# VectorE takes three units' exponentials in place of one, GpSimd takes five roots, and the jobs between are dealt anew

### What is the reference?

```python
x = x + attn(_layernorm(x))
x = x + ffn(_layernorm(x))

def _layernorm(x, axis=-1, eps=1e-05):
    m = jnp.mean(x, axis=axis, keepdims=True)
    v = jnp.var(x, axis=axis, keepdims=True)
    return (x - m) / jnp.sqrt(v + eps)

# attn, q and k rotated, 16 heads of width 8
scores = jnp.einsum('bhqd,bhkd->bhqk', q, k) * scale
scores = jnp.where(causal, scores, jnp.finfo(scores.dtype).min)
attn = jax.nn.softmax(scores, axis=-1)
out = jnp.einsum('bhqk,bhkd->bhqd', attn, v)
```

### What does the change do?

VectorE makes the exponentials of three units: that of the last group of the fourth stretch, as before, and one each in the third and fourth group of the fifth stretch. Five of the inverse roots of the layer norms (the last preparation's and those of the first four finishes) are computed on GpSimd with a power, in place of a first guess and seven steps of refinement on VectorE. The code could also move whole rows to GpSimd, but that list is empty. The jobs of stretches four to six get other places, and so do the nine passes. GpSimd's loop now visits jobs at every unit.

```diff
@@ -117,6 +117,8 @@
 
 GROUPS_BY_DVE = {
     (3, 3): 2,
+    (4, 3): 2,
+    (4, 2): 2,
 }
 
 
@@ -167,10 +169,14 @@
 BUFFER = {u: n % NPB for n, u in enumerate(UNITS_BY_ACT)}
 LAST_IN_BUFFER = {u: UNITS_BY_ACT[n - NPB] for n, u in enumerate(UNITS_BY_ACT) if n >= NPB}
 PASS_TABLE = {
-    (3, 3): (0, 0, 1, 3, 8, 9, 10, 10, 10),
+    (3, 3): (0, 0, 3, 3, 4, 5, 6, 6, 6),
+    (4, 3): (1, 3, 3, 5, 5, 6, 11, 12, 12),
+    (4, 2): (0, 2, 4, 4, 6, 6, 6, 11, 15),
 }
 AFTER_TABLE = {
-    (3, 3): 16,
+    (3, 3): 15,
+    (4, 3): 16,
+    (4, 2): 16,
 }
 VALUES_OF_DVE_AFTER = {u: AFTER_TABLE[UNITS[u]["i"], UNITS[u]["g"]] for u in UNITS_BY_DVE}
 PASS_PLACES = {u: PASS_TABLE[UNITS[u]["i"], UNITS[u]["g"]] for u in UNITS_BY_DVE}
@@ -256,6 +262,7 @@
 WARM_KEYS = 0
 WARM_UNITS = ()
 ROWS_BY_POOL = 2
+ROWS_BY_GPSIMD = ()
 
 
 FINISH_CUTS = (5, 7)
@@ -271,9 +278,9 @@
     (0, 0, 2, 2, 2),
     (0, 1, 1, 3, 6, 6, 7, 11, 15, 15),
     (6, 9, 10, 11, 12, 18, 22, 23, 25, 30, 34, 37, 40),
-    (0, 0, 0, 8, 11, 17, 26, 34, 34, 34, 35, 37, 40, 45, 47, 53, 53, 53, 57, 59, 62, 65, 68, 72, 73, 78, 83, 83, 83),
-    (5, 9, 10, 17, 18, 25, 31, 35, 41, 42, 45, 46, 51),
-    (0, 5, 13, 13, 13, 21, 21, 28, 28, 35, 35, 37, 45, 46, 51, 53, 55),
+    (2, 5, 6, 8, 11, 17, 20, 24, 34, 35, 35, 40, 40, 42, 47, 48, 51, 55, 55, 57, 65, 65, 68, 72, 72, 78, 86, 87, 87),
+    (5, 9, 11, 17, 19, 25, 31, 35, 38, 46, 46, 49, 54),
+    (2, 5, 7, 14, 15, 22, 23, 29, 29, 30, 32, 37, 39, 40, 45, 51, 55),
 )
 
 
 
...
+ROOT_OF = {("L2", c): ("L1", c) for c in range(NPREP) if c > 3} | {("M2", c): ("M1", c) for c in range(NFINISH)}
+ROOTS = [job for job in JOBS if job in ROOT_OF]
...
+            def root_or_rows(name, c):
+
+                nt = FINISHES[c][1] if name in FINISH else TC
+                if (name, c) in ROOT_OF:
+                    pool.wait_ge(moments_made, MOMENTS.index(ROOT_OF[name, c]) + 1)
+                    v = var[:, 0, 0:nt]
+                    then(nc.gpsimd.tensor_scalar(v, mv[:, 0, 0:nt, 1], EPS, None, ALU.add))
+                    nc.gpsimd.tensor_tensor(rstd[:, 0, 0:nt], v, minus_half[:, 0:nt], ALU.pow).then_inc(roots_made, 1)
...
+                for n in JOBS_AT.get(u, ()):
+                    root_or_rows(*JOBS[n])
...
-                elif name == "L2":
+                elif name == "L2" and (name, c) not in ROOT_OF:
+                    dve.wait_ge(moments_made, MOMENTS.index(("L1", c)) + 1)
                     inverse_sqrt(then, 0, TC)
-                elif name == "L3":
+                elif name == "L3" and (name, c) not in ROWS_BY_GPSIMD:
+                    if ("L2", c) in ROOT_OF:
+                        dve.wait_ge(roots_made, ROOTS.index(("L2", c)) + 1)
                     rows(PREPS[c][0], TC, xn[:, chunk(c) % 2])
...
                 elif name == "M1":
-                    spread(t0, 0, nt)
-                elif name == "M2":
-                    inverse_sqrt(then, 0, nt)
-                elif name == "M3":
+                    spread(t0, 0, nt, moments_made)
+                elif name == "M3" and (name, c) not in ROWS_BY_GPSIMD:
+                    dve.wait_ge(roots_made, ROOTS.index(("M2", c)) + 1)
                     rows(t0, nt, ln[:, :, :])
```

More of the change, by code:

```diff
@@ L319 @@
 PRODUCTS_AT, PRODUCTS = products()
+MOMENTS = [(name, c) for name, c in JOBS if name in ("L1", "M1")]
+ROOT_OF = {("L2", c): ("L1", c) for c in range(NPREP) if c > 3} | {("M2", c): ("M1", c) for c in range(NFINISH)}
+ROOTS = [job for job in JOBS if job in ROOT_OF]
+ROW_JOBS_BY_POOL = [job for job in JOBS if job in ROWS_BY_GPSIMD]
 COPIES_AT = dict(zip(ACT_PLACES, READ_BY_ACT[1:]))
@@ L329, in awaited @@
     before = [other for other in PRODUCTS[:PRODUCTS.index(job)] if SPARE_BANK.get(other) == mine]
-    needs = before[-1:] + ([(INPUT_OF[name], c)] if name in INPUT_OF else [])
+    needs = before[-1:] + ([(INPUT_OF[name], c)] if name in INPUT_OF and (INPUT_OF[name], c) not in ROWS_BY_GPSIMD else [])
     return max((JOB[need] for need in needs if need in JOB), default=None)
@@ L493, in build @@
         y_ready = sem("y_ready")
+        moments_made = sem("moments_made")
+        roots_made = sem("roots_made")
+        rows_made = sem("rows_made")
         end_turned = sem("end_turned")
@@ L759, in _ @@
                                     ALU.subtract).then_inc(query_parts, 1)
+            def root_or_rows(name, c):
[5 more added lines that the diff above has]
+                    nc.gpsimd.tensor_tensor(rstd[:, 0, 0:nt], v, minus_half[:, 0:nt], ALU.pow).then_inc(roots_made, 1)
+                elif (name, c) in ROWS_BY_GPSIMD:
+                    pool.wait_ge(roots_made, ROOTS.index((name[0] + "2", c)) + 1)
+                    first = (FINISHES if name == "M3" else PREPS)[c][0]
+                    if name == "M3" and c:
+                        pool.wait_ge(job_full, FULL["X", c - 1])
+                    if name == "L3" and c > 3:
+                        pool.wait_ge(job_full, FULL["T", c - 1])
+                    for t in range(nt):
+                        dst = ln[:, t, :] if name == "M3" else xn[:, chunk(c) % 2, t, :]
+                        ins = normal_row(nc.gpsimd, dst, 0, t, first + t)
+                    ins.then_inc(rows_made, 1)
             for u, unit in enumerate(UNITS):
@@ L775, in _ @@
                         nc.gpsimd.dma_start(key_slot(r, 1), parts[:, 0, part, local(1)]).then_inc(keys_by_pool[1], 16)
[L776 to L790, removed]
+                if unit["diagonal"]:
+                    pool.wait_ge(exp_ready, EXPS_THROUGH[u])
+                    buf = probabilities(u)
+                    if unit["kind"] in ("mid", "wide"):
+                        edges = [buf.rearrange("p (h q) -> p h q", h=4)[:, :, 0:P]]
+                    elif unit["kind"] == "half":
+                        edges = [buf[:, e * CH:e * CH + 2 * P].rearrange("p (h q) -> p h q", h=2) for e in range(2)]
+                    else:
+                        heads = buf.rearrange("p (h q) -> p h q", h=2)
+                        edges = [heads[:, :, place:place + P] for _, _, _, place in pieces(unit["kind"])]
+                    for edge in edges:
+                        ins = nc.gpsimd.affine_select(out=edge, in_=edge, compare_op=ALU.is_ge, fill=0.0, base=0,
+                                                      pattern=[[0, edge.shape[1]], [1, P]], channel_multiplier=-1)
+                    ins.then_inc(masked, 1)
+                for n in JOBS_AT.get(u, ()):
+                    root_or_rows(*JOBS[n])
             pool.wait_ge(end_squared, END_TILES)
@@ L1050, in take @@
                     by_tile = product[:, 0:nt * P].rearrange("p (t d) -> p t d", t=nt)
+                if name in ("L1", "M1"):
+                    finished = sum(job in ROW_JOBS_BY_POOL for job in JOBS[:n])
+                    if finished:
+                        dve.wait_ge(rows_made, finished)
                 if name == "L1":
                     dve.wait_ge(x_in[chunk(c)], 16)
-                    spread(PREPS[c][0], 0, TC)
+                    spread(PREPS[c][0], 0, TC, moments_made)
                 elif name == "QK":
                     second_queries_and_keys()
-                elif name == "L2":
+                elif name == "L2" and (name, c) not in ROOT_OF:
+                    dve.wait_ge(moments_made, MOMENTS.index(("L1", c)) + 1)
                     inverse_sqrt(then, 0, TC)
-                elif name == "L3":
+                elif name == "L3" and (name, c) not in ROWS_BY_GPSIMD:
+                    if ("L2", c) in ROOT_OF:
+                        dve.wait_ge(roots_made, ROOTS.index(("L2", c)) + 1)
                     rows(PREPS[c][0], TC, xn[:, chunk(c) % 2])
@@ L1440, in job @@
                         pe.wait_ge(second_rows, TC)
+                    if ("L3", c) in ROWS_BY_GPSIMD:
+                        pe.wait_ge(rows_made, ROW_JOBS_BY_POOL.index(("L3", c)) + 1)
                     for t in range(TC):
@@ L1453, in job @@
                 elif name == "X":
+                    if ("M3", c) in ROWS_BY_GPSIMD:
+                        pe.wait_ge(rows_made, ROW_JOBS_BY_POOL.index(("M3", c)) + 1)
                     for t in range(nt):
```

### What does the profiler show before the change?

How to read it: one execution, slowest core, us unless ns; L and a number is a source line. 1 busy time by engine, 2 the same in 40 slices (tenths; PEclk the granted TensorE clock), 3 DMA queues, 4 the chain that set the end, 5 groups by cost and what they waited for, 6 DMA issues and landing times.

```text
span 290.2 us, 7549 instructions
## 1 busy us (share of the span) xinstructions
PE 275.2 (95%) x3009; PEld 105.9 (37%) x3011; DVE 148.8 (51%) x415; ACT 270.0 (93%) x313; POOL 68.3 (24%) x142
## 2 busy tenths in 40 slices
PE   7978989999999999999999999999999999999996
PEld 3744332222132222132234334454344445434454
DVE  6876957686142376534367976410621612515114
ACT  8778899899999999999998999999999999999952
POOL 3646465423404013030040040201103010103003
PEclk9999999999999999999999999999999999999999
DMA  6444443004520000000000540001000001000000
GB/s 197 123 108 105 127 112 112 2 1 110 151 68 2 5 0 2 0 2 0 2 0 2 162 130 3 2 3 38 0 3 3 2 2 36 2 2 2 21 0 18
DMA packets 15832, 12.08 MB, mean 42 GB/s; under 512 B 2145, under 2 KB 14802, under 8 KB 15794
## 3 DMA queue, kind: packets, MB, share of 16 engines
q1 hardware_dynamic: 15026, 10.90, 13.5%
q0 software_dynamic: 192, 0.39, 0.5%
q10 hardware_dynamic: 576, 0.26, 0.3%
HBM read 4.21 MB, written 1.05 MB: 18 GB/s over the span
## 4 chain that ended last, share of the span: by engine, by line
PE 50%; ACT 26%; issue 15%; DVE 7%; ACTq 0%; DVEq 0%
ACT pbuf L874 25%; PE po L1388 23%; PE ps L1360 14%; PE ps L1528 2%; PE pm L1404 1%; PE pm L1398 1%; PE pm L1458 1%; PE pm L1410 1%; PE pm L1466 1%; PE ps L1404 1%; DVE rest L973 1%; PE pm L1452 1%; DVE rot L980 1%; DVE xn L573 1%; PE pm L1462 1%
## 5 line engine op out<-in xcount | busy, mean ns | idle before, releaser
L874 ACT ACTIVATE pbuf<-ps 128x1024 f32<-128x1024 f32 (+1 forms) x279 | 252.6, 1077 | 6.7 <-PE ps L1360 5.7
L1388 PE MATMUL po<-pbuf,va 128*9 128x256 f32 (+3 forms) x1792 | 143.4, 425 | 0.8 <-DVE oq L953 0.5
L1360 PE MATMUL ps<-qst,kst 64*128 64x256 bf16 (+3 forms) x892 | 96.4, 297 | 6.2 <-ACT pbuf L874 2.7
L788 POOL TENSOR_SCALAR_AFFINE_SELECT pbuf<-pbuf 128x256 f32<-128x256 f32 (+1 forms) x104 | 49.5, 500 | 190.0 <-ACT pbuf L874 188.1
L1360 PEld LDWEIGHTS ps<-qst,kst 64*128 64x128 bf16 x892 | 30.7, 94 | 104.4 <-ACT pbuf L874 78.6
L1388 PEld LDWEIGHTS po<-pbuf,va 128*9 128x9 f32 x1792 | 35.3, 89 | 54.4 <-issue 31.7
L953 DVE STREAM_TRANSPOSE oq<-po 128x256 f32<-128x256 f32 (+1 forms) x24 | 12.9, 539 | 54.4 <-PE po L1388 54.1
L973 DVE TENSOR_TENSOR rest<-pm,sinT 32x512 f32<-32x512 f32 x16 | 11.0, 687 | 0.3
L1103 DVE TENSOR_TENSOR lg<-pm,rbias 128x24 f32<-128x24 f32 (+1 forms) x4 | 0.7, 180 | 15.1 <-PE pm L1458 15.1
L1404 PE MATMUL ps<-xnT,wqkv 128*128 128x256 f32 (+1 forms) x24 | 7.9, 458 | 0.0
L1121 DVE TENSOR_TENSOR xs<-pm,xs 128x512 f32<-128x512 f32 (+1 forms) x4 | 2.5, 624 | 10.5 <-PE pm L1466 10.5
(11 more groups left out here) (193 smaller groups left out, 209.2 us busy)
## 6 DMA issues: line engine op xcount, KB each, us to landing
qst<-parts SPq DMA_DIRECT2D x18, 128.0 KB, 2.5
kst<-parts SPq DMA_DIRECT2D x18, 128.0 KB, 2.7
xs<-x_dram SPq DMA_DIRECT2D x4, 256.0 KB, 3.5
cosT<-rope_c_dram SPq DMA_DIRECT2D x3, 256.0 KB, 3.9
sinT<-rope_s_dram SPq DMA_DIRECT2D x3, 256.0 KB, 4.2
out_dram<-xs SPq DMA_DIRECT2D x3, 256.0 KB, 2.3
kst<-parts SPq DMA_DIRECT2D x8, 64.0 KB, 2.2
qst<-parts SPq DMA_DIRECT2D x7, 64.0 KB, 2.4
```

The costliest lines, as they stand in the source:

```text
L788: ins = nc.gpsimd.affine_select(out=edge, in_=edge, compare_op=ALU.is_ge, fill=0.0, base=0, pattern=[[0, edge.shape[1]], [1, P]], channel_ ...
L874: nc.scalar.activation(probs[:, :, 0:width], ps[:, SLOT[u], :, 0:width], ACT.Exp, scale=SCALE).then_inc(exp_ready, 1)
L1360: ins = nc.tensor.matmul(ps[:, SLOT[u], e, place:place + n], side(kst, e)[:, g * 2 + pair, key:key + P], side(qst, e)[:, g * 2 + pair, q:q ...
L1388: ins = nc.tensor.matmul(po[32 * j:32 * j + DH + 1, output(i, g, q0, n)], va[:, kt, g * GH + j, :], probabilities(u)[:, at:at + n], start= ...
```

### How long did it take before?

| | before |
|---|---|
| time, median of 3 runs | 292.51 us (292.24 to 292.63) |
| time of the profiled execution | 292.11 us |
| its span | 290.2 us |
| TensorE busy | 275.2 us (95%) |
| ScalarE busy | 270.0 us (93%) |
| VectorE busy | 148.8 us (51%) |
| GpSimd busy | 68.3 us (24%) |
| exponentials on ScalarE (line 874) | 279, 252.6 us |
| values' matmuls (line 1388) | 1792, 143.4 us |
| scores' matmuls (line 1360) | 892, 96.4 us |
| granted TensorE clock | 0.998 |

### What was expected?

ScalarE was taken to bound the kernel where the change acts. 292.5 - 1.9 (two exponentials) + 0.4 (0.2 per new unit) = 291.0 us; closer passes and better places made it 290.8, between 289.7 and 292.4.

### Did it help?

Change in run time: +0.54%.

The kernel after the change takes 293.95 us (293.75 to 294.24, 3 runs) against 292.51 us before. The ratio is 1.0054, with a 95% interval of 1.0034 to 1.0074: it is slower by 1.4 us. The profiled execution took 293.95 us, its span is 292.1 us.

A forecast was written before the change was run, and what follows sets the result against it.

The forecast's parts named there:

- ScalarE bounds the stretch, and an exponential takes it 0.95 us: From 195 to 210 us ScalarE is busy 14.81 of 15.00 us; each exponential given up is worth up to 0.95 us.
- less 0.2 us: Taken off at each new unit, because ScalarE had idled 0.27 and 0.96 us for scores around VectorE's existing unit.
- 0.83 us of TensorE a unit: TensorE's real need where the change acts: 0.61 us of scores and 1.05 us of values for two units.
- Nine passes of at most 1.23 us a unit fit, since VectorE is a third busy over some 60 us: On VectorE, added passes take at most 11 us a unit, 22 us in some 60 us about a third busy.
- The passes may hold up transposes and products, so that TensorE waits and then ScalarE, and it ends at 293.5 us: Rival: up to three passes in a row delay TensorE, then ScalarE, several times about 0.5 us; slower by over 0.2%: 0.13.
- The new slots are read at once: At the new units VectorE should read the scores' slot at once, with no output transpose ahead of the first pass.
- The jobs dealt anew cost nothing: Nothing was taken off for the jobs' new places; closer passes and better places together gave a small gain, 291.0 to 290.8.
- The roots save nothing on the path and make room: Five roots, about 2 us each, moved from VectorE to GpSimd: no gain on the path, but room for the passes.

### Why was the prediction wrong?

The prediction was 290.8 us, a gain of 1.7; the change cost 1.4 us. **The main cause of the loss: the two new units stand so close that their eighteen passes fill VectorE, and what queues behind the passes stops ScalarE and TensorE.** (A unit is 128 x 1024 scores, whose exponentials VectorE makes in nine passes.) VectorE is busy 27.1 of the 29 us from 197 to 226 us. With fourteen of these passes left out, and both units still off ScalarE, the ratio to before was 1.0007 (0.9987 to 1.0028) and not 1.0054 (1.0034 to 1.0074), and the exponentials ended 1.1 us earlier. With only one of the two units on VectorE the ratio was 1.0005 (0.9985 to 1.0025) or 1.0033 (1.0016 to 1.0051). Two more reasons keep the kernel from any gain even then. The new order of the jobs costs about 1 us, nearly as much as the full queue, and a unit taken off ScalarE is worth far less than its exponential. The parts, each from one trace of a kernel, as the time from the wait that all kernels have at 160 us to the end of the last exponential:

| part | us |
|---|---|
| the new order of the jobs, with the roots, no new unit | +0.98 |
| the third group's unit alone | -0.36 |
| the fourth group's unit alone | -0.09 |
| both together beyond these (1.65 - 0.98 + 0.36 + 0.09) | +1.12 |
| the change | +1.65 |

The +1.12 us is a remainder, and another run bears it out: taking the passes out of the change gives 1.65 - 0.55 = 1.10 us. That run holds what the passes of each unit cost by itself too; without passes the two units are worth 0.98 - 0.55 = 0.43 us together, and one by one with passes 0.45 us, so by itself neither unit's passes cost much. One trace in eight was 0.5 us off in a part in which all kernels agree, so 0.36 and 0.09 us, taken one by one, are not sure; that the two are worth some 0.4 us together, and not 1.7, rests on three traces besides that without new units. From the forecast of -1.7 us to the +1.65 us measured it is 3.35 us: 1.25 because the two units gave 0.45 us and not 1.7, 1.12 for the full queue, 0.98 for the new order.

Step by step:

- *ScalarE bounds the stretch, and an exponential takes it 0.95 us.* Nearly right; four take 3.77 us and three 2.86, so one more costs 0.91. The step from there, that each one taken off is worth about that much, less 0.2 us, failed. One unit was worth 0.36 us and the other 0.09. I had read 0.83 us of TensorE a unit as room. But the unit's work for TensorE stays, and ScalarE no longer covers it. At the first new unit ScalarE waited 0.50 us at once: TensorE had made two units' scores at 196.85 us and then 1.05 us of values, so that the next scores began at 198.37 us, and only three slots of scores lie between the engines. At the second, 16 units later and with the passes taken out, TensorE had the late values to do among two other products and brought scores every 1.10 to 1.31 us.
- *Nine passes of at most 1.23 us a unit fit, since VectorE is a third busy over some 60 us.* This is the step that failed most plainly. The price of a pass was about right (0.69 to 1.31 us, some 10 us a unit), the window was wrong: the tables put all eighteen between 197.6 and 225.6 us. In the 29 us around them the jobs took 8.57 us before (6.70 us in the new order without new units), and the passes come on top. I had the tables in the diff and averaged over the wrong stretch.
- *The passes may hold up transposes and products, so that TensorE waits and then ScalarE, and it ends at 293.5 us.* I had this as the strongest way to the other side and gave slower 0.13. It is what happened, at other places: the second new slot was read late, so TensorE's next scores waited 0.30 us and ScalarE 0.47 us at 212.89 us; the router's product ended at 219.49 us and its logits stood behind a pass until 220.09 us; and TensorE waited 0.80 us for the last pass at 225.61 us. ScalarE's wait of 0.78 us for the logits at 221 us isn't the passes' alone, as it was 0.78 us without either new unit too, where the product came later.
- *The new slots are read at once.* True for the first. The second was read at 211.19 us, right behind the ninth pass of the first; TensorE had begun its scores 1.75 us before, at 209.44 us. With the first unit given back VectorE stood idle for 4.42 us ahead of it and read it 0.65 us after TensorE began.
- *The jobs dealt anew cost nothing.* This failed too: they cost 0.98 us by the trace, with the roots and the new places of the old unit's passes; the timed ratio of that run, 1.0014 (0.9992 to 1.0036), doesn't tell it from zero. Of this, 0.73 us came back when two products were moved one unit earlier, to units at which no block of values is due. Up to 0.34 us of that can be a step of VectorE on the logits that took 0.52 us beside a mask of GpSimd, and 0.18 us where none ran. The other 0.25 us is left open.
- *The roots save nothing on the path and make room.* No run speaks against it: with the roots on GpSimd, no new unit and those two products moved, the ratio was 1.0006 (0.9985 to 1.0028). In the change VectorE waits three times for a root of GpSimd, 6.4 us in all, at 138.94, 172.44 and 253.83 us, and no wait of ScalarE follows within 5 us. A root alone was not moved back.

A rule on reading TensorE bears on the first point; its busy time and its spans both hid how little it could still take. By the Trainium skill, Perfetto Trace Analysis, Identifying the Most-Contended Engine, the busy share of matmuls isn't a good measure of how near TensorE is to its peak, and the share of the peak rate that its matmuls reach and the busy share of weight loads are to be read. The trace agrees on the first half: TensorE showed 14.87 of 15.00 us busy in a stretch in which ScalarE set the pace. On the second half it asks for care: the weight loads show 36% of the span, and yet ScalarE waited 7.5 us in all for scores.

### What carries over to other kernels?

Work moved off the busiest engine is worth only what its supplier can follow with: look at the pace of the supplier, unit by unit, at the very place, and at where the moved unit's later work will land. Sum the load of the engine that takes the work over the stretch in which the tables put it, not over a phase; where it comes near full, everything in its queue can be late. In queues of fixed order one place matters: here a short product behind a block of values stood 1.05 us behind the scores that it could have followed, and moving two such products one unit earlier gave back 0.73 us.

### What did the runs show of the hardware?

GpSimd got slower while VectorE made its passes. The small masks of GpSimd from 197 to 226 us, first before, then after, then with the passes taken out:

```profile
L788 POOL TENSOR_SCALAR_AFFINE_SELECT pbuf<-pbuf 128x256 f32<-128x256 f32 x5 | 1.9, 408 | 0.0
```

```profile
L821 POOL TENSOR_SCALAR_AFFINE_SELECT pbuf<-pbuf 128x256 f32<-128x256 f32 x5 | 5.6, 1132 | 1.1 <-ACT pbuf L909 1.1
```

```profile
L821 POOL TENSOR_SCALAR_AFFINE_SELECT pbuf<-pbuf 128x256 f32<-128x256 f32 x6 | 2.9, 508 | 0.5 <-ACT pbuf L909 0.3
```

A mask of 128 x 256 takes 1132 ns in the mean in place of 408, and an addition of 128 x 128 takes 938 in place of 460; without the passes they take 508 and 450. The two masks of 128 x 512 in the same stretch did not change (637, 638 and 638 ns). The Trainium skill, GPSIMD Engine Reference, Specifications, says that GpSimd shares its interfaces to SBUF with VectorE and contends with VectorE's instructions of two SBUF inputs, or in a two-port mode; six of the nine passes have two such inputs, and the trace agrees. It goes the other way too: VectorE's subtraction on the logits took 0.49 to 0.56 us in the three kernels in which a mask of GpSimd had begun just before it, and 0.18 or 0.19 us in the other five. What this cost the kernel was not measured apart from VectorE's queue.

TensorE's clock fell after a wait. With all three units and their passes, but the jobs and roots as before the change (299.52 us), TensorE waited 3.20 us for a pass of VectorE, up to 214.59 us. Busy time by stretch of that kernel, with the granted clock third from the end of each row:

```profile
209.00:214.00 5.00, 2.39 (x40) 0.80 (x32) 4.62 (x15) 3.38 (x4) 1.51 (x2) 1.00 0.00 0
214.00:216.00 2.00, 1.41 (x17) 0.45 (x17) 1.67 (x2) 0.00 (x0) 0.00 (x0) 0.66 0.04 8
```

```profile
217.00:218.00 1.00, 1.00 (x9) 0.44 (x8) 0.77 (x3) 0.31 (x1) 0.00 (x0) 0.50 0.03 8
218.00:219.00 1.00, 1.00 (x20) 0.35 (x19) 0.97 (x2) 1.00 (x2) 0.00 (x0) 0.98 0.00 0
```

The granted clock was 1.00 up to 214 us and 0.66 in the mean from 214 to 216 us, so part of that stretch ran at the lower level of 1.2 GHz; it was 0.50, all at that level, from 217 to 218 us, and 0.98 behind it. Eight matmuls of values that took 0.62 us elsewhere took 1.04 us there. So this wait of TensorE for VectorE was paid twice. The wait of 0.80 us in the change was not: the granted clock stayed at 1.00 from 225 to 240 us.
